# Attention and FFN layer: both halves of p turned in one DMA transpose for two of the four tiles of a chunk

**Profile.** One profiled execution on the slowest core, in us unless ns is written; L12 is line 12 of the kernel. 1 busy time (PEld: TensorE's weight loads), 2 busy tenths in 40 slices (PEclk: granted clock), 3 DMA queues, 4 the chain that ended last, 5 costly groups with the idle time before them and its releaser, 6 DMA issues.

```text
span 2144.8 us, 46393 instructions
## 1 busy us (share of the span) xinstructions
PE 2119.8 (99%) x13016; PEld 1145.6 (53%) x13016; DVE 1767.1 (82%) x4086; ACT 1620.6 (76%) x2346; POOL 1164.6 (54%) x619
## 2 busy tenths in 40 slices
PE   7999999999999999999999999999999999999999
PEld 3455555555555555555555555555555555555555
DVE  7778777877888888888888888888888888888876
ACT  6877777777777777777777777777777777777644
POOL 3555555555555555555655565556555555555400
PEclk9999999999999999999999999999999999999999
DMA  7998888888898888888888788878978888889621
GB/s 176 184 168 160 158 155 157 163 152 160 160 162 156 158 165 154 162 160 164 156 163 159 153 162 162 164 154 166 159 155 157 158 162 156 161 161 159 118 60 39
DMA packets 1201900, 330.09 MB, mean 154 GB/s; under 512 B 1125232, under 2 KB 1201328, under 8 KB 1201840
## 3 DMA queue, kind: packets, MB, share of 16 engines
q1 hardware_dynamic: 1197696, 325.16, 79.8%
q10 hardware_dynamic: 4144, 4.19, 0.6%
HBM read 49.28 MB, written 4.26 MB: 25 GB/s over the span
## 4 chain that ended last, share of the span: by engine, by line
PE 93%; SPq 2%; DVE 2%; DMA 1%; ACT 1%; issue 1%; POOL 0%; ACTq 0%; DVEq 0%; POOLq 0%
PE o_ps L600 29%; PE s_ps L584 29%; PE u_ps L562 14%; PE u_ps L574 8%; PE u_ps L612 4%; PE o_ps L612 4%; PE s_ps L659 3%; SPq L327 1%; PE o_ps L781 1%; PE u_ps L781 1%; SPq L323 1%; DMA pT<-p_hl 1%; ACT prob L814 0%; DVE mx L1220 0%; DVE stage L1423 0%
## 5 line engine op out<-in xcount | busy, mean ns | idle before, releaser
L501 POOL TENSOR_TENSOR p_hl<-prob,p_hl 128x1024 f16<-128x1024 f32 x512 | 1091.7, 2132 | 836.6 <-ACT p_hl L823 835.5
L814 ACT ACTIVATE prob<-s_ps,nbias,cst 128x1024 f32<-128x1024 f32 x512 | 616.6, 1204 | 393.7 <-DVE nbias L1222 392.1
L1220 DVE TENSOR_REDUCE mx<-s_ps 128x1 f32<-128x1024 f32 x512 | 625.9, 1222 | 273.9 <-PE s_ps L584 267.8
L600 PE MATMUL o_ps<-pT,v 128*128 128x512 f16 x3072 | 745.9, 379 | 5.0 <-DMA pT<-p_hl 5.0
L584 PE MATMUL s_ps<-kT,qT 128*128 128x512 f16 x3072 | 746.6, 379 | 0.1
L823 ACT CAST p_hl<-prob 128x1024 f16<-128x1024 f32 x512 | 535.5, 1046 | 44.9 <-ACT prob L814 1.3
L600 PEld LDWEIGHTS o_ps<-pT,v 128*128 128x128 f16 x3072 | 300.1, 98 | 369.1 <-issue 8.8
L584 PEld LDWEIGHTS s_ps<-kT,qT 128*128 128x128 f16 x3072 | 295.1, 98 | 306.1 <-DVE kT L1202 0.5
L562 PE MATMUL u_ps<-xnT,w_hl 128*128 (+1 forms) x1518 | 368.9, 379 | 1.2 <-DVE w_hl L1144 1.2
L562 PEld LDWEIGHTS u_ps<-xnT,w_hl 128*128 128x128 f16 x1518 | 148.4, 98 | 180.6 <-issue 4.8
L574 PEld LDWEIGHTS u_ps<-w_hl,xnT 128*128 (+1 forms) x3048 | 180.8, 98 | 29.7
(11 more groups left out here) (121 smaller groups left out, 1574.1 us busy)
## 6 DMA issues: line engine op xcount, KB each, us to landing
w_raw<-w_qkv SPq DMA_DIRECT2D x132, 192.0 KB, 2.8
pT<-p_hl SPq DMA_TRANSPOSE x1024, 3.2
wo_raw<-w_out SPq DMA_DIRECT2D x64, 128.0 KB, 2.7
stage<-rows SPq DMA_DIRECT2D x64, 128.0 KB, 3.8
out<-acc SPq DMA_DIRECT2D x15, 256.0 KB, 2.1
acc<-x ACTq DMA_DIRECT2D x1, 2944.0 KB, 12.0
rows<-cst SPq DMA_DIRECT2D x64, 1.0 KB, 3.2
xnT<-stage SPq DMA_TRANSPOSE x47, 2.5
```

Source lines behind the costliest of these rows:

```text
L501: nc.gpsimd.tensor_tensor(p_hl[:, i, LO, :], prob[:, i, :], p_hl[:, i, HI, :], ALU.subtract).then_inc(p_lo, 1)
L600: mm = nc.tensor.matmul(o_ps[c_par][:, :], v[:, par, a, t * P:(t + 1) * P], pT[:, c_par, b, t, :], start=m == 0, stop=m == len(PV) - 1)
L814: nc.scalar.activation(prob[:, i, :], s_ps[i % 2][:, :], ACT.Exp, bias=nbias[:, c:c + 1], scale=col(EXP_SC + head_par), accum_out=rsum[:, ...
L1220: nc.vector.reduce_max(mx[:, c:c + 1], s_ps[i % 2][:, :], X).then_inc(s_max, 1)
```

**Old kernel.**

| | before |
|---|---|
| median of three runs | 2145.24 us (2145.1 to 2147.49) |
| profiled execution, its time / its span | 2146.97 us / 2144.8 us |
| PE busy | 2119.8 us (99%) |
| DVE / ACT / POOL busy | 1767.1 / 1620.6 / 1164.6 us |
| queue q1: share of 16 engines | 79.8% |
| granted TensorE clock | 1.0 |

**Reference program.**

```python
x = x + attn(layernorm(x), w_qkv, w_out)
x = x + ffn(layernorm(x), w1, w2, w3)

def attn(x, w_qkv, w_out):            # x: 4 x 1024 x 256, 16 heads of 128
    q, k, v = split(x @ w_qkv)
    logits = einsum('bkpsd,bktd->bkpst', q, k) * HEAD_DIM ** -0.5
    p = softmax(logits, axis=-1)      # 1024 x 1024 for each head
    return einsum('bkpst,bktd->bkpsd', p, v) @ w_out

def ffn(x, w1, w2, w3):               # 256 -> 704 -> 256, ternary weights
    hidden = sigmoid(x @ q(w1).T) * (x @ q(w2).T)
    return hidden @ q(w3).T
```

**Modification.** For tiles 0 and 1 of every chunk one transpose of 128 x 2048 takes the place of the two of 128 x 1024; it is issued after the low half is written. Tiles 2 and 3 keep two transposes. The semaphore that told that the high matmuls were done (`pv_hi`) is dropped, and high transposes now wait for all 24 matmuls (`pv_done`). For tiles 0 and 1 the low arrival is the same semaphore as the high one.

```diff
+TOGETHER = 2
...
+        p_both = p_hl[:, :, :, :].rearrange("p c a s -> p c (a s)")
+        pT_all = pT[:, :, :, :, :].rearrange("p c a t q -> p c (a t) q")
...
-        lo_in = [sem(f"lo_in{i}") for i in range(CT)]
-
-        pv_hi, pv_done = sem("pv_hi"), sem("pv_done")
+        lo_in = [hi_in[i] if i < TOGETHER else sem(f"lo_in{i}") for i in range(CT)]
+
+        pv_done = sem("pv_done")
...
+            def turn_both(c_par, i):
+                sp.dma_start_transpose(out=pT_all[:, c_par, :, i * P:(i + 1) * P],
+                                       in_=p_both[:, i, :]).then_inc(hi_in[i], 16)
...
             for i in range(CT):
-                sp.wait_ge(p_hi, i + 1)
-                turn_high(0, i)
-                if i < CT - 2:
+                if i < TOGETHER:
                     sp.wait_ge(p_lo, i + 1)
-                    turn_low(0, i)
+                    turn_both(0, i)
+                else:
+                    sp.wait_ge(p_hi, i + 1)
+                    turn_high(0, i)
...
                         if not (first and r == 0):
-                            sp.wait_ge(pv_hi, pvs)
-                        sp.wait_ge(p_hi, tiles)
-                        turn_high((r + 1) % 2, i)
-                        sp.wait_ge(ident_set, 1)
-                        if not (first and r == 0):
                             sp.wait_ge(pv_done, pvs)
-                        sp.wait_ge(p_lo, tiles)
-                        turn_low((r + 1) % 2, i)
+                        if i < TOGETHER:
+                            sp.wait_ge(p_lo, tiles)
+                            turn_both((r + 1) % 2, i)
+                        else:
+                            sp.wait_ge(p_hi, tiles)
+                            turn_high((r + 1) % 2, i)
+                            sp.wait_ge(ident_set, 1)
+                            sp.wait_ge(p_lo, tiles)
+                            turn_low((r + 1) % 2, i)
...
-                    if m == len(PV_HI) - 1:
-                        mm.then_inc(pv_hi, 1)
```

**Predicted.** The prediction took TensorE, busy 200.00 of 200 us in the middle, to bound the kernel, not the DMA queue. It summed 2145.2 less about 0.4 to 2144.8 us, range 2142.3 to 2147.5.

**After the run.** Change in run time: +0.15%.

| | before | changed |
|---|---|---|
| median of 20 runs each | 2145.12 us (2143.81 to 2147.49) | 2148.12 us (2144.73 to 2151.41) |
| ratio, 95% interval | | 1.0015 (1.0009 to 1.0021) |
| profiled execution, its time / its span | 2146.97 / 2144.8 us | 2149.94 / 2147.8 us |

The forecast was 2144.8 us with a range up to 2147.5; the kernel lost 3.0 us instead. The runs after the change also spread nearly twice as far (6.7 against 3.7 us).

The account below looks back on a forecast made before the run.

Parts of the forecast that it names:

- TensorE sets the end, the queue doesn't: In the steady middle TensorE is busy 200.00 of 200 us at full clock, so the DMA queue does not set the end.
- The 5.0 us of waits are the most that can be won: Whole kernel: the multiplication by v waited only 5.0 us for transposed p, the most quicker delivery can win there.
- The high halves of tiles 0 and 1 start later, but these are not the last ones wanted: Each chunk: these halves start when the low half is ready; the high half of tile 3 is wanted last.
- Two issues of 1.24 us saved per chunk: SyncE issues six transposes instead of eight per chunk, saving about 2 x 1.24 us of queue time.
- A double one lands after 4.6 us: A 128 x 2048 transpose lands after an estimated 4.6 us, carried on from 2.5 and 3.2 us for smaller ones.
- The slack of 3.9 us swallows it: Tile 3's high half has 3.9 us slack before its chunk's first multiplication; a push of 1.4 us is swallowed.
- The later gate is covered: Waiting for all 24 matmuls in place of 16 is covered by the wait for the low half.
- a delay of tile 3 in the ramp: In the ramp a double transfer may hold up tile 3's high half by as much as fewer issues give back, 1 us.
- The rival that it named as strongest: Middle: at 1.8 us extra per double transpose, 0.8 us a chunk stays uncovered, making 2247 us; slower in all: 0.09.

**Why the prediction was wrong.**

Main cause. The high halves of tiles 0 and 1 now wait in an in-order queue for low halves, and everything behind them starts later. With only this order changed in the old kernel (two transposes kept, all signals kept) it took 2151.61 us against 2146.32, 1.0026 (1.0016 to 1.0035), and the fastest of its runs (2150.24 us) was slower than the slowest of the old kernel beside it (2148.17 us). With the changed kernel's waits and two single transposes in place of the double one it was 1.0014 (1.0005 to 1.0023), the ratio of the change itself, 1.0015. Three versions in which no high half was held came out at 1.0001 (high transposes wait for all 24 matmuls), 1.0004 (the dropped signal and repeated wait of the change) and 1.0005 (the later wait and the dropped signal), each with 1 inside its interval. The profiles say the same: TensorE was idle for 25.0 to 26.1 us in the four kernels without a hold, the old one among them, for 27.6 us in the changed one, and for 26.8 to 28.6 us in the four others that hold the high halves of two tiles.

Point by point:

- "TensorE sets the end, the queue doesn't": right for the middle (200.00 of 200 us busy before and after), and the reason why the loss is only 0.15%.
- "The 5.0 us of waits are the most that can be won": right as a bound on a win. Nothing bounded the loss. The waits rose to 7.1 us, though kernels that hold nothing also showed up to 6.6. The forecast took the small waits as a ceiling; they were the sign of the places (ramp and end) where the queue had no slack.
- "The high halves of tiles 0 and 1 start later, but these are not the last ones wanted": the step that failed. It gave their delay no cost. They are not wanted last, but they stand ahead of the one that is, in a queue that issues in order. In the first chunk the queue used to issue the first high transpose at 30.70 us while the low half was being made. Now it waits until 33.07 us, the high half of tile 3 leaves at 40.58 instead of 39.66 us, and the first multiplication by p starts 0.98 us later, counted from an earlier matmul (20.75 us after it, against 19.77). In the three kernels that hold them with single transposes it is 21.13 to 21.14 us, in the four that hold nothing there 19.70 to 19.89. Six kernels that hold the halves of the first chunk for all or some tiles, the changed one among them, waited 1.7 to 4.6 us there; before, and in the four that don't, it was 0.7 to 0.9 us. In this chunk the cost is shown; where the rest of the 3 us is lost is not.
- "Two issues of 1.24 us saved per chunk": mis-sized. A double transpose holds the queue for a median of 1.94 us, and for up to 4.83 us, against 2 x 1.24 us for two single ones. So each saves 0.5 us at the median, and a chunk 1.1 us instead of the 2.5 of the forecast; right behind the weight loads two of them took 5.28 us, where the four single ones of the same chunk took 5.45 us with the gaps between. The Trainium skill, Perfetto Trace Analysis, section "DMA Instruction — HWDGE (DVE, Sync)", says that this slice covers the lock and the making of descriptors and not the movement of data. The trace agrees that it isn't the movement: the slice is 1.19 us for 128 x 512, 1.24 for 128 x 1024 and 1.94 for 128 x 2048 in the median, while the landing takes 2.5, 3.2 and 4.4 us.
- "A double one lands after 4.6 us": right in size; the median in the changed kernel is 4.4 us.
- "The slack of 3.9 us swallows it": read from one chunk and with the median landing, and true in nearly all of the middle. In the one chunk that stalled there the last high half left 5.42 us ahead of its matmul instead of 6.60 and took 5.3 us to land instead of 3.2; TensorE stalled by 0.47 us. At the end of the attention it stalled once by 1.33 us, where before it stalled by 0.31 and 0.25; but the kernel with the later wait alone, which lost nothing measurable, stalled by 0.46 and 0.74 us there.
- "The later gate is covered": right within the noise. With high transposes waiting for all 24 matmuls and nothing else changed the kernel measured 1.0001 (0.9992 to 1.0011).
- The forecast did name a delay of tile 3 in the ramp as possible, but weighed it evenly against a gain. The rival that it named as strongest, a double transpose that costs the DMA engines more, is refuted for this kernel: the queue's share of the engines was 79.8% before and 79.5% after.

The transfer's own size showed when the last wanted half came by it: with all four tiles double the kernel measured 1.0060, with all four held but single 1.0033. A good part of that came by the clock, see below.

What stays open: the hold in the first 33 chunks only and the hold in the rest only each gave 1.0013, and both together no more. The ramp of single profiles also scatters without any hold: TensorE was busy 120.29 us of the first 140 before, and 119.03 and 119.70 in two kernels that hold nothing, where the changed kernel had 119.56. Why the hold costs 5.3 us with all signals and waits kept and 2.8 us with the fewer waits of the changed kernel was not tried; the queue has fewer instructions between its transfers in the latter, which would fit, but that is argued and not shown. The versions without a hold lie 0.7 to 1.1 us above before in the median, within their intervals, so up to a third of the 3 us may come from the later wait and the dropped signal.

**What to carry to other kernels.**

In a queue that issues in order, merging two transfers makes the first wait for the data of the second, and all that stands behind waits too: look at what the queue does in the gap, not only at when the merged data is wanted. Where small waits for a queue remain in a kernel that another engine bounds, they mark the stretches without slack; read the change's cost there, in the ramp and at the end. A margin read from one chunk with the median landing isn't the margin of all: margins in the kernel before went down to 4.3 us (605.33 to 609.64 us), and its landings of 128 x 1024 up to 6.1 us. And compare waits of single profiles with those of variants that should cost nothing before you build on a difference of 1 or 2 us. Fewer and larger transfers won nothing where bytes, not transfers, filled the DMA engines.

**What the hardware showed beyond that.**

- A transpose twice as large, 128 x 2048, held the queue for 1.3 to 4.8 us (median 1.94), and landed after 4.4 us, against 1.24 and 3.2 us for 128 x 1024. The packets fell by 8,192 in all for 256 transposes fewer, 32 each, while bytes and engine time stayed. The rate was 325.12 MB in 79.5% of 2147.8 us, 190 GB/s of engine time. The Trainium skill, DMA: Bandwidth & Descriptors, section "Latency and other measured facts", gives an effective bandwidth of 261 GB/s for DMA transposes with a non-contiguous middle dimension; this queue, which also carries the weight loads, comes to 190. The two needn't be the same measure, since packet times overlap (before, the share was 1.27 from 54 to 58 us), which would make 190 too low as a rate; for this kernel the measurement decides.
- An idle stretch of TensorE of 4.64 us, behind steady work, halved the granted clock until some 6 us after it, in the kernel with all four tiles turned by double transposes: six matmuls took 2.72 us instead of 1.46. One of 3.43 us did the same there at 2005 us. With all four tiles held and single, the wait in the same place was 3.79 us and the clock stood at 0.50 from 46 to 48 us. The Trainium skill, TensorE: Matmul & The Clock Gate, section "HAM oscillation — how this bites in real kernels", tells of waits for DMA that make TensorE start slow again; the trace agrees. In the changed kernel the longest such wait was 1.72 us and the clock stayed at 1.00. Idle time at the very start was different: the kernel before had stretches of 7.49 and 4.12 us without a matmul in its first 14.3 us, with next to no work ahead of them, and every window there shows 1.00.
